# Smoothing rows by a small DMA and DVE shuffles, x of all tiles loaded first, and new orders for all engines

## The chip, the cores and the metric

The kernel runs on the 8 NeuronCores of one Trainium2 chip. Each core handles 4 of the 32 batches; nothing is exchanged between cores. The metric is device time in microseconds of the slowest core. Engines are called TensorE (PE in the profile; PEld is its weight load), VectorE (DVE), ScalarE (ACT), GpSimd (POOL) and SyncE (SP, which only issues DMAs here).

## The reference

The input x is 32 batches of 128 rows by 1024 columns, ctx_4096 the same shape.

```
x = x + softmax(layernorm(x) @ ctx.T) @ ctx                    # per batch, 128 x 128 scores
y = layernorm(x).bfloat16
q(v, inv): s = max(max|v*inv| / 127, 1e-8) per row;  round(v*inv / s), s
g = (q(y, inv_gate) @ w_gate.T) * s * s_wgate                  # 1024 -> 512
u = (q(y, inv_up)   @ w_up.T)   * s * s_wup
h = clip(silu(g) * u, -10, 10).bfloat16                        # 128 x 512
x = x + (q(h, inv_inter) @ w_down.T) * s * s_wdown             # 512 -> 1024
```

The smoothing vectors inv_gate and inv_up have 1024 entries each; every one of a tile's 128 rows is multiplied with the same vector.

## The kernel before

A tile is one batch, 128 rows on the 128 partitions; there are TILES = 4 per core, numbered 0 to 3. Every step is a pair stage:tile, such as y_made0:3 (left half of y of tile 3), and four tables written out by hand (DVE_ORDER, ACT_ORDER, POOL_ORDER, PE_ORDER) give each engine its list; an engine works through its list strictly in order, each step waiting on semaphores for its inputs (made, L224). A stage may be on different engines for different tiles. A fifth table, LOADS, is the order in which SP issues the DMAs of the inputs, all of them at the start; BUSY says how many filler matmuls on a constant tile TensorE does ahead of a step (stay_busy, L702).

Stages of one tile: x_stats0/1 and x_mean (L542, L548, DVE), x_rstd (POOL, three small instructions, L424 to L428), x_centred (L244 on DVE, L452 on ACT), x_turned0/1 (TensorE, 4 transposes each, L713), x_t_kept0/1 (PSUM to SBUF, L458 on ACT), scored (L726, needs the transposed context ctx_t), row_max (L560), exp_bias (L252), exp_made (L465), probs_turned and probs_t_kept (L732, L471), exp_inv (L566), attended0/1 (L741, needs ctx), y_made0/1 (L573, reads PSUM and x, sums up), y_mean (L259), y_squared (L477, ACT), y_var (L265), y_rstd (L434), y_normed (L272, bf16), smoothed_gate/up (L280, times the smoothing row), most_ (L581, row maximum), scale_ (L291), inverse_ (L588), rounded_ (L298 on POOL, L483 on ACT), q_turned_ (L756), q_kept_ (L593 on DVE, L489 on ACT), projected_gate/up (L786), gate_made (L603), silu_made (L500), up_made (L612), inter_made (L306), inter_clipped (L312), then smoothed_inter (L320), most, scale, inverse, rounded, turned and kept for inter, lowered0/1 (L803), down_scaled0/1 (L621), res_added0/1 (L326), and the store by SP (L393 to L397). Six steps "checked" look whether the weights are exact in bf16 (L510 on ACT, L634 on DVE); silu_loaded loads ACT's table for silu (L495). The second round that follows an inexact weight does not run here.

Constant rows lie copied on all 128 partitions: smooth_all (inv_gate and inv_up, 2048 columns) and other_all (s_gate, s_up, inv_inter, s_down). Before the change each is made by a DMA that reads the row 128 times, once per partition (L381), which is 512 KB for each of inv_gate, inv_up and s_down and 256 KB for the other three. One tile of x, of ctx or of ctx_t is 512 KB, half a weight matrix (w_gate:0, w_gate:1 and so on) 1024 KB. The first step of an engine that needs a row waits for its DMA (L279).

Single PSUM banks tie tiles together: scored:1 waits for probs_t_kept:0, attended0:1 for y_made0:0, projected_gate:1 for gate_made:0, lowered0:1 for down_scaled0:0. projected_gate and projected_up wait at their first tile for both halves of their weights (await_weights).

## Time and profile before

| what | value |
|---|---|
| median of 3 runs (lowest, highest) | 83.47 us (82.94, 84.59) |
| the profiled execution's own time | 82.45 us |
| its span on the slowest core, core 1 | 80.6 us |
| spans of the cores | 79.0 to 80.6 us |
| mean granted TensorE clock of the cores, of full speed | 0.942 to 0.982 |
| busy TensorE, DVE, ACT, POOL | 62.3, 57.0, 40.8, 47.4 us (77, 71, 51, 59% of the span) |
| HBM read, written | 14.94 MB, 2.10 MB |

The span goes from the first to the last instruction of one core; the rest of the profiled execution's time lies around it. All rows below are of core 1. Times are us from the span's start unless marked ns. A row's bracket [idle before <-releaser] says how long the engine was idle ahead of it and what ended that. "x2" is the number of instructions that a row puts together.

### The profile page before, as it was taken

To read this page: it belongs to the slowest core of one execution; us is meant where nothing else is said; L and a number is where in the kernel's file an instruction comes from. 1 tells how busy PE (TensorE), PEld (TensorE's weight loads), DVE (VectorE), ACT (ScalarE), POOL (GpSimd) and SP (SyncE) were. 2 spreads that over 40 slices of the span, in tenths; PEclk is the share of its full clock that TensorE was granted. 3 is DMA by queue.
4 is the path that set the end of the run, shared out by engine and by line. 5 is a ranking of instruction groups with operands and counts; after the bars stand their busy time and mean duration, and the time that the engine had idled before them with its cause. 6 is when DMAs were issued, how large, how long until landed. Compare 5 with 4: busy or idle time off the path is not lost.

```text
span 80.6 us, 1194 instructions; the slowest of 8 cores (79.0 to 80.6 us)
## 1 busy us (share of the span) xinstructions
PE 62.3 (77%) x388; PEld 40.4 (50%) x388; DVE 57.0 (71%) x119; ACT 40.8 (51%) x61; POOL 47.4 (59%) x57
## 2 busy tenths in 40 slices
PE   4999999599896989799259929995789889982000
PEld 4999894389646878194044315532344243330000
DVE  2280027604299899979799999896999799899200
ACT  6103121590426767788676932999795642600000
POOL 3033000507997169994969968999889339990000
PEclk9999999999999999999999999999999999999975
DMA  0979999999999998479999996100000000156940
GB/s 24 268 199 303 313 262 405 291 289 321 287 297 366 342 360 295 176 262 349 329 344 306 360 377 260 45 8 0 4 4 0 8 0 0 41 220 250 381 147 22
DMA packets 4329, 17.16 MB, mean 213 GB/s; under 512 B 480, under 2 KB 480, under 8 KB 3552
## 3 DMA queue, kind: packets, MB, share of 16 engines
q1 hardware_dynamic: 4320, 17.04, 63.9%
q8 instruction: 5, 0.08, 0.4%
q14 instruction: 4, 0.03, 0.2%
HBM read 14.94 MB, written 2.10 MB: 211 GB/s over the span
## 4 chain that ended last, share of the span: by engine, by line
DMA 24%; POOL 24%; DVE 15%; issue 9%; SPq 8%; PE 8%; ACT 4%; DVEq 1%; POOLq 0%
DMA xs<-x 24%; POOL contexts L280 5%; PE wide_ps L803 4%; POOL contexts L298 4%; DVE most L581 4%; DVE xs L621 4%; POOL inter_b L312 3%; PE wide_ps L741 2%; SPq L375 2%; POOL inter L298 2%; POOL x_rstd L426 2%; SPq L381 2%; POOL yb L272 2%; SPq L377 2%; DVE ys L573 2%
## 5 line engine op out<-in xcount | busy, mean ns | idle before, releaser
L280 POOL TENSOR_TENSOR contexts<-yb,smooth_all 128x1024 f32<-128x1024 bf16 x6 | 13.8, 2311 | 0.9 <-DVE yb L272 0.6
L581 DVE TENSOR_REDUCE most<-contexts 128x1 f32<-128x1024 f32 x8 | 9.6, 1204 | 1.1 <-POOL contexts L280 1.1
L786 PE MATMUL gate_ps<-w_f,q_gate_t 128*128 128x512 bf16 x32 | 7.9, 387 | 1.7 <-DVE q_gate_t L593 1.6
L803 PE MATMUL wide_ps<-w_f,qi_t 128*128 128x512 bf16 x32 | 8.2, 389 | 0.3 <-DVE xs L621 0.2
L726 PE MATMUL score_ps<-contexts,xnt 128*128 128x128 f32 x64 | 8.1, 279 | 0.5 <-ACT xnt L458 0.5
L542 DVE BATCH_NORM_STATS2 x_st<-xs 128x6 f32<-128x512 f32 x8 | 5.3, 687 | 4.2 <-DMA xs<-x 4.1
L424 POOL TENSOR_TENSOR x_var<-x_mv,eps 128x1 f32<-128x1 f32 x4 | 1.7, 421 | 11.1 <-DVE x_mv L548 11.1
L510 ACT ACTIVATE junk_act<-w_f 128x2048 bf16<-128x2048 uint16 x4 | 7.6, 1904 | 1.1 <-DMA w_f<-w_up 0.7
L458 ACT ACTIVATE xnt<-turn_ps 128x512 f32<-128x512 f32 x8 | 4.5, 596 | 7.2 <-PE turn_ps L713 7.2
L741 PE MATMUL wide_ps<-contexts,probs_t 128*128 128x512 f32 x16 | 7.8, 611 | 0.3 <-ACT probs_t L471 0.2
L726 PEld LDWEIGHTS score_ps<-contexts,xnt 128*128 128x128 f32 x64 | 7.4, 192 | 1.0 <-issue 1.0
L697 PE MATMUL score_ps<-warm 128*128 128x128 f32 x30 | 5.8, 384 | 1.0 <-DVE warm L532 1.0
L697 PEld LDWEIGHTS score_ps<-warm 128*128 128x128 f32 x30 | 5.7, 295 | 1.0 <-DVE warm L532 1.0
L621 DVE SCALAR_TENSOR_TENSOR xs<-wide_ps,q_scale,other_all 128x512 f32<-128x512 f32 x8 | 5.8, 739 | 0.2 <-PE wide_ps L803 0.2
L452 ACT ACTIVATE ys<-xs,x_mv 128x1024 f32<-128x1024 f32 x3 | 3.4, 1148 | 4.9 <-DVE x_mv L548 4.9
L713 PE MATMUL turn_ps<-ident,ys 128*128 128x128 f32 x32 | 4.4, 277 | 1.7 <-ACT ys L452 1.7
L483 ACT ACTIVATE contexts<-contexts,q_inv 128x1024 f32<-128x1024 f32 x4 | 4.6, 1148 | 2.4 <-DVE q_inv L588 2.4
L573 DVE SCALAR_TENSOR_TENSOR ys<-wide_ps,exp_inv,xs 128x512 f32<-128x512 f32 x8 | 5.8, 742 | 0.0
L786 PEld LDWEIGHTS gate_ps<-w_f,q_gate_t 128*128 128x128 bf16 x32 | 2.9, 96 | 5.7 <-issue 2.5
L326 POOL TENSOR_TENSOR xs<-xs,ys 128x512 f32<-128x512 f32 x4 | 5.4, 1391 | 0.0
L477 ACT ACTIVATE yb<-ys,y_neg_mean 128x1024 bf16<-128x1024 f32 x4 | 4.6, 1149 | 1.6 <-POOL y_neg_mean L259 1.6
L434 POOL TENSOR_TENSOR y_rstd<-y_var,minus_half 128x1 f32<-128x1 f32 x4 | 2.2, 556 | 5.2 <-DVE y_var L265 5.0
(87 smaller groups left out, 129.8 us busy)
## 6 DMA issues: line engine op xcount, KB each, us to landing
contexts<-ctx_t SPq DMA_DIRECT2D x4, 512.0 KB, 13.7
contexts<-ctx SPq DMA_DIRECT2D x4, 512.0 KB, 15.1
w_f<-w_gate SPq DMA_DIRECT2D x2, 1024.0 KB, 23.1
w_f<-w_up SPq DMA_DIRECT2D x2, 1024.0 KB, 26.3
w_f<-w_down SPq DMA_DIRECT2D x2, 1024.0 KB, 25.8
xs<-x SPq DMA_DIRECT2D x3, 512.0 KB, 15.9
out<-xs SPq DMA_DIRECT2D x3, 512.0 KB, 3.5
smooth_all<-smooth_rows SPq DMA_DIRECT2D x2, 512.0 KB, 12.9
```

Of the source, the lines that this page charges most:

```text
L280: eng.tensor_tensor(smooth[which][:, t, :], yb[:, t, :], inv[which], ALU.mult).then_inc(signal("smoothed_" + NAMES[which], n), 1)
L326: eng.tensor_tensor(res[:, t, half(h)], res[:, t, half(h)], ys[:, t, half(h)], ALU.add).then_inc(signal(f"res_added{h}", n), 1)
L510: act.activation(junk_act[:], w_low16[:, which, c * CHECK:(c + 1) * CHECK, 0], ACT.Copy, accum_out=w_low[:, i:i + 1]).then_inc(checked["ac ...
L542: dve.bn_stats(x_st[:, t, 6 * h:6 * h + 6], xs[:, t, half(h)]).then_inc(signal(f"x_stats{h}", n), 1)
L573: dve.scalar_tensor_tensor(out=ys[:, t, half(h)], in0=wide_ps[h][:], scalar=exp_inv[:, t, :], in1=xs[:, t, half(h)], op0=ALU.mult, op1=ALU ...
L581: dve.tensor_reduce(most[:, t, which:which + 1], quantised(which, t), AX_X, ALU.max, apply_absolute_value=True).then_inc(signal("most_" + ...
L621: dve.scalar_tensor_tensor(out=res[:, t, half(h)], in0=wide_ps[h][:], scalar=q_scale[:, t, DOWN:DOWN + 1], in1=s_down[:, half(h)], op0=ALU ...
L697: pe.matmul(warm_ps, warm[:], warm[:], start=True, stop=True)
L726: last = pe.matmul(scores, xnt[:, t, c, :], cts[:, t, c, :], start=(c == 0), stop=(c == DC - 1))
L741: pe.matmul(wide_ps[h][:], probs_t[:, t, :], cs[:, t, half(h)], start=True, stop=True).then_inc(signal(f"attended{h}", n), 1)
L786: last = pe.matmul(ps[:], q_t[which][:, t, c, :], weight(part, which, c * I, (c + 1) * I), start=(part == 0 and c == 0), stop=(part == par ...
L803: last = pe.matmul(wide_ps[h][:], qi_t[:, t, c, :], weight(part, DOWN, lo, lo + HALF), start=(part == 0 and c == 0), stop=(part == parts - ...
```

## The change

The smoothing rows no longer come by a 128-fold DMA. DVE clears smooth_all at the very start; SP then loads the 2048 columns into partitions 0, 32, 64 and 96 alone (32 KB); four DVE steps, row_spread0 to 3, each shuffle 512 columns so that each group of 32 partitions gets its first partition's row. The first smoothing of an engine waits for the two pieces of its row. The other rows still come by DMA. The order of the loads is new, with x of all tiles among the first eight and s_up ahead of most contexts. All four engine lists are new, with stages moved between engines, and so is the table of filler matmuls (26 in place of 32). The helper made now counts a stage's signals in the order of the list, so that tiles may come in any order.

Moved onto DVE: x_centred:1 and :3, x_t_kept0:0, y_mean:0, :1 and :3, y_var:2 and :3, smoothed_up:1, smoothed_inter:0, rounded_inter:1, inter_clipped:2, q_kept_up:2, q_kept_inter:0, scale_up:1, scale_gate:2, scale_up:3, scale_inter:0 and :2, besides the clear and the shuffles. Off DVE: checked:1 and :2, exp_bias:1 and :3, y_normed:1, smoothed_gate:1, smoothed_inter:1, inter_made:0, q_kept_up:3, q_kept_inter:1, res_added1:2, scale_gate:0 and :1, scale_up:2. ACT takes rounded_gate:0 and :2, rounded_up:0, rounded_inter:0, checked:1 and :2, q_kept_inter:1 and q_kept_up:3, and gives x_centred:1 and :3, x_t_kept0:0, rounded_inter:1, q_kept_up:2 and q_kept_inter:0. POOL has 36 steps in place of 43.

The diff, without the old lists of ACT, POOL and TensorE:

```diff
--- before.py
+++ after.py
@@ -31,52 +31,51 @@
 
 
 LOADS = """
-x0_half:0 x0_half:1 ctx_t:0 ctx:0 x:1 ctx_t:1 ctx:1 inv_gate:0 inv_up:0 x:2 ctx_t:2 ctx:2 x:3 ctx_t:3 ctx:3
-w_gate:0 w_gate:1 s_gate:0 w_up:0 w_up:1 s_up:0 inv_inter:0 s_down:0 w_down:0 w_down:1
+x0_half:1 x0_half:0 ctx_t:0 x:1 ctx:0 x:2 ctx_t:1 x:3 s_up:0 ctx:1 ctx_t:2 smooth_rows:0 ctx_t:3 ctx:2 ctx:3
+w_gate:0 s_gate:0 w_up:1 w_gate:1 w_up:0 w_down:1 w_down:0 s_down:0 inv_inter:0
 """
 BUSY = """
-scored:0:3 probs_turned:0:6 attended0:0:2 scored:1:3 probs_turned:1:6 attended0:1:2 x_turned0:2:2 scored:2:3
-x_turned1:3:5
+scored:0:4 x_turned0:1:6 attended0:2:2 q_turned_gate:0:7 attended1:3:4 q_turned_up:2:3
 """
 LAST_HALVES = (0, 1)
 DVE_ORDER = """
-x_stats0:0 x_stats1:0 x_mean:0 x_centred:0 row_max:0 exp_bias:0 x_stats0:1 exp_inv:0 x_stats1:1 x_mean:1
-y_made0:0 y_made1:0 y_var:0 row_max:1 exp_bias:1 exp_inv:1 x_stats1:2 x_stats0:2 x_mean:2 most_up:0 y_made0:1
-y_made1:1 most_gate:0 x_stats1:3 x_stats0:3 y_var:1 scale_gate:0 x_mean:3 inverse_gate:0 scale_up:0 row_max:2
-inverse_up:0 exp_bias:2 y_normed:1 smoothed_gate:1 exp_inv:2 q_kept_gate:0 most_gate:1 y_made1:2 scale_gate:1
-inverse_gate:1 y_made0:2 most_up:1 checked:1 inverse_up:1 row_max:3 exp_bias:3 y_normed:2 exp_inv:3 gate_made:0
-checked:2 y_made0:3 most_gate:2 y_made1:3 q_kept_gate:1 inverse_gate:2 most_up:2 up_made:0 scale_up:2
-inter_made:0 inverse_up:2 gate_made:1 smoothed_gate:3 up_made:1 most_gate:3 scale_gate:3 inverse_gate:3
-most_up:3 gate_made:2 inverse_up:3 most_inter:0 up_made:2 q_kept_gate:3 inverse_inter:0 inter_made:2
-smoothed_inter:1 q_kept_up:3 checks_summed:0 most_inter:1 gate_made:3 scale_inter:1 most_inter:2 inverse_inter:1
-up_made:3 inverse_inter:2 inter_made:3 q_kept_inter:1 inter_clipped:3 judged:0 down_scaled1:0 down_scaled0:0
-most_inter:3 down_scaled1:1 scale_inter:3 inverse_inter:3 down_scaled0:1 down_scaled1:2 res_added1:2
-down_scaled0:2 down_scaled1:3 res_added0:2 down_scaled0:3 res_added1:3 res_added0:3
+x_stats1:0 x_stats0:0 x_mean:0 x_centred:0 x_t_kept0:0 x_stats1:1 x_stats0:1 row_max:0 x_mean:1 exp_bias:0
+x_centred:1 exp_inv:0 x_stats0:2 x_stats1:2 x_mean:2 y_made0:0 x_stats1:3 x_stats0:3 row_max:1 x_mean:3
+x_centred:3 y_made1:0 exp_inv:1 y_mean:0 row_spread3:0 row_spread1:0 y_var:0 row_spread0:0 row_spread2:0
+row_max:2 exp_bias:2 y_made0:1 exp_inv:2 y_made1:1 y_mean:1 most_gate:0 y_made0:2 y_var:1 y_made1:2 most_up:0
+inverse_gate:0 scale_up:0 row_max:3 inverse_up:0 smoothed_up:1 most_up:1 q_kept_gate:0 exp_inv:3 scale_up:1
+y_var:2 inverse_up:1 most_gate:1 y_made1:3 y_normed:2 inverse_gate:1 y_made0:3 y_mean:3 gate_made:0 most_gate:2
+q_kept_gate:1 scale_gate:2 y_var:3 inverse_gate:2 most_up:2 up_made:0 smoothed_gate:3 inverse_up:2 most_gate:3
+gate_made:1 scale_gate:3 up_made:1 inverse_gate:3 most_up:3 q_kept_up:2 smoothed_inter:0 scale_up:3 most_inter:0
+inverse_up:3 scale_inter:0 gate_made:2 inverse_inter:0 up_made:2 q_kept_gate:3 q_kept_inter:0 inter_made:2
+most_inter:1 inter_clipped:2 scale_inter:1 gate_made:3 inverse_inter:1 rounded_inter:1 most_inter:2 up_made:3
+scale_inter:2 inter_made:3 inverse_inter:2 inter_clipped:3 checks_summed:0 down_scaled1:0 judged:0
+down_scaled0:0 most_inter:3 down_scaled1:1 scale_inter:3 inverse_inter:3 down_scaled0:1 down_scaled1:2
+down_scaled0:2 res_added0:2 down_scaled1:3 down_scaled0:3 res_added1:3 res_added0:3
 """
 ACT_ORDER = """
...
+x_t_kept1:0 exp_made:0 x_t_kept0:1 probs_t_kept:0 x_t_kept1:1 x_centred:2 x_t_kept1:2 exp_made:1 x_t_kept0:2
+probs_t_kept:1 y_squared:0 x_t_kept0:3 x_t_kept1:3 exp_made:2 probs_t_kept:2 y_squared:1 checked:0
+rounded_gate:0 exp_made:3 silu_loaded:0 y_squared:2 probs_t_kept:3 rounded_up:0 checked:3 q_kept_up:0
+rounded_gate:1 y_squared:3 checked:2 rounded_gate:2 q_kept_up:1 silu_made:0 rounded_up:2 q_kept_gate:2 checked:4
+silu_made:1 rounded_gate:3 rounded_up:3 rounded_inter:0 silu_made:2 q_kept_up:3 checked:5 silu_made:3 checked:1
+q_kept_inter:1 rounded_inter:2 q_kept_inter:2 rounded_inter:3 q_kept_inter:3
 """
 POOL_ORDER = """
...
+x_rstd:0 x_rstd:1 x_rstd:2 exp_bias:1 x_rstd:3 y_rstd:0 y_normed:0 smoothed_gate:0 smoothed_up:0 scale_gate:0
+y_rstd:1 y_mean:2 y_normed:1 exp_bias:3 smoothed_gate:1 y_rstd:2 rounded_up:1 scale_gate:1 smoothed_gate:2
+smoothed_up:2 y_rstd:3 y_normed:3 scale_up:2 smoothed_up:3 inter_made:0 inter_clipped:0 inter_made:1
+inter_clipped:1 smoothed_inter:1 smoothed_inter:2 smoothed_inter:3 res_added1:0 res_added0:0 res_added1:1
+res_added0:1 res_added1:2
 """
 PE_ORDER = """
...
+x_turned1:0 x_turned0:0 scored:0 x_turned0:1 probs_turned:0 x_turned1:1 attended0:0 scored:1 x_turned1:2
+attended1:0 x_turned0:2 probs_turned:1 x_turned1:3 x_turned0:3 scored:2 attended0:1 attended1:1 probs_turned:2
+attended0:2 attended1:2 scored:3 q_turned_gate:0 probs_turned:3 attended1:3 attended0:3 q_turned_up:0
+projected_gate:0 q_turned_up:1 q_turned_gate:1 projected_up:0 projected_gate:1 q_turned_gate:2 projected_up:1
+q_turned_up:2 projected_gate:2 projected_up:2 q_turned_gate:3 q_turned_up:3 q_turned_inter:0 projected_gate:3
+projected_up:3 lowered1:0 q_turned_inter:1 lowered0:0 flag_summed:0 q_turned_inter:2 lowered1:1 lowered0:1
+lowered1:2 q_turned_inter:3 lowered0:2 lowered1:3 lowered0:3
 """
 
 
@@ -111,8 +110,8 @@
     CHECK = WHALF
     CHECKS = 3 * WCOLS // CHECK
     SPLIT = 2048
-    SMOOTH_ROWS = {"inv_gate": (0, D), "inv_up": (D, 2 * D)}
-    ROWS = SMOOTH_ROWS | {"s_gate": (0, I), "s_up": (I, 2 * I), "inv_inter": (2 * I, 3 * I), "s_down": (3 * I, 3 * I + D)}
+    SMOOTH_PIECES = {"gate": (0, 1), "up": (2, 3)}
+    ROWS = {"s_gate": (0, I), "s_up": (I, 2 * I), "inv_inter": (2 * I, 3 * I), "s_down": (3 * I, 3 * I + D)}
 
     with ExitStack() as stack:
         def sb(name, shape, dt=F32):
@@ -202,6 +201,7 @@
         ct_in = [sem(f"ct_in{t}") for t in range(LAID_OUT)]
         w_in = [[sem(f"w_{n}_in{c}") for c in range(2)] for n in ("gate", "up", "down")]
         row_in = {k: sem(f"row_{k}_in") for k in ROWS}
+        smooth_cleared, smooth_rows_in = sem("smooth_cleared"), sem("smooth_rows_in")
         warm_made, consts_made, ident_made = sem("warm_made"), sem("consts_made"), sem("ident_made")
         checked = {"act": sem("w_checked_act"), "dve": sem("w_checked_dve")}
         w_low_added, w_flag_summed, w_flag_made = sem("w_low_added"), sem("w_flag_summed"), sem("w_flag_made")
@@ -224,7 +224,9 @@
         def made(stage, n):
 
             at, (again, t) = where[stage], divmod(n, TILES)
-            same = [k for k in range(TILES) if at.get(k) == at[t]]
+            same = sorted(at_tile for at_tile in at if at[at_tile] == at[t])
+            if not again:
+                same = [k for s, k in ORDERS[at[t]] if s == stage]
             return signal(stage, n), again * len(same) + same.index(t) + 1
 
         def first_here(stage, n):
@@ -275,7 +277,8 @@
         def smooth_y(eng, n, which):
             t = n % TILES
             if first_here("smoothed_" + NAMES[which], n):
-                eng.wait_ge(row_in["inv_" + NAMES[which]], 16)
+                for k in SMOOTH_PIECES[NAMES[which]]:
+                    eng.wait_ge(*made(f"row_spread{k}", 0))
             eng.wait_ge(*made("y_normed", n))
             eng.tensor_tensor(smooth[which][:, t, :], yb[:, t, :], inv[which],
                               ALU.mult).then_inc(signal("smoothed_" + NAMES[which], n), 1)
@@ -375,10 +378,12 @@
                     sp.dma_start(cs[:, t, :], ctx[t]).then_inc(c_in[t], 16)
                 if kind == "ctx_t":
                     sp.dma_start(cts[:, t, :, :], ctx_t[t]).then_inc(ct_in[t], 16)
+                if kind == "smooth_rows":
+                    sp.wait_ge(smooth_cleared, 1)
+                    sp.dma_start(smooth_all[0:P:32, :], smooth_rows.partition_broadcast(P // 32)).then_inc(smooth_rows_in, 16)
                 if kind in ROWS:
                     lo, hi = ROWS[kind]
-                    to, of = (smooth_all, smooth_rows) if kind in SMOOTH_ROWS else (other_all, other_rows)
-                    sp.dma_start(to[:, lo:hi], of[:, lo:hi].partition_broadcast(P)).then_inc(row_in[kind], 16)
+                    sp.dma_start(other_all[:, lo:hi], other_rows[:, lo:hi].partition_broadcast(P)).then_inc(row_in[kind], 16)
                 for which, weights in enumerate(("w_gate", "w_up", "w_down")):
                     if kind == weights:
                         cols = slice(t * WHALF, (t + 1) * WHALF)
@@ -422,9 +427,9 @@
                 t = n % TILES
                 pool.wait_ge(*made("x_mean", n))
                 pool.tensor_tensor(x_var[:, t, :], x_mv[:, t, 1:2], eps[:], ALU.add).then_inc(x_var_done, 1)
-                pool.wait_ge(x_var_done, n + 1)
+                pool.wait_ge(x_var_done, made("x_rstd", n)[1])
                 pool.tensor_tensor(x_rstd[:, t, :], x_var[:, t, :], minus_half[:], ALU.pow).then_inc(x_pow_done, 1)
-                pool.wait_ge(x_pow_done, n + 1)
+                pool.wait_ge(x_pow_done, made("x_rstd", n)[1])
                 pool.tensor_scalar(x_neg_rstd[:, t, :], x_rstd[:, t, :], -1.0, 0.0,
                                    ALU.mult, ALU.add).then_inc(signal("x_rstd", n), 1)
 
@@ -530,6 +535,7 @@
         @block.vector
         def _(dve):
             dve.memset(warm[:], 1.0).then_inc(warm_made, 1)
+            dve.memset(smooth_all[:], 0.0).then_inc(smooth_cleared, 1)
             dve.memset(minus_half[:], -0.5).then_inc(consts_made, 1)
             dve.memset(eps[:], LN_EPS).then_inc(consts_made, 1)
             dve.memset(ones[:], 1.0).then_inc(consts_made, 1)
@@ -552,6 +558,12 @@
                 dve.wait_ge(*made(f"x_turned{h}", n))
                 dve.tensor_copy(xnt[:, t, h * m:(h + 1) * m, :], turn_ps[h][:].rearrange(
                     "p (c q) -> p c q", c=m)).then_inc(signal(f"x_t_kept{h}", n), 1)
+
+            def spread_row(k):
+
+                piece = smooth_all[:, k * HALF:(k + 1) * HALF]
+                dve.wait_ge(smooth_rows_in, 16)
+                dve.stream_shuffle(piece, piece, [0] * 32).then_inc(signal(f"row_spread{k}", 0), 1)
 
             def row_max(n):
 
@@ -605,7 +617,7 @@
 
             def up_out(n):
                 t = n % TILES
-                if n == 0:
+                if first_here("up_made", n):
                     dve.wait_ge(row_in["s_up"], 16)
                 dve.wait_ge(*made("projected_up", n))
                 dve.wait_ge(*made("scale_up", n % TILES))
@@ -669,6 +681,7 @@
             step = both(dve) | {
                 "x_stats0": lambda n: stats_x(n, 0), "x_stats1": lambda n: stats_x(n, 1), "x_mean": mean_x,
                 "x_t_kept0": lambda n: keep_x_t(n, 0), "x_t_kept1": lambda n: keep_x_t(n, 1),
+                **{f"row_spread{k}": lambda _, k=k: spread_row(k) for k in range(4)},
                 "row_max": row_max, "exp_inv": inverse_sum,
                 "y_made0": lambda n: add_attention(n, 0), "y_made1": lambda n: add_attention(n, 1),
                 "most_gate": lambda n: most_of(n, GATE), "most_up": lambda n: most_of(n, UP),
@@ -778,7 +791,7 @@
                     elif n == 1:
                         pe.wait_ge(*made("probs_t_kept", TILES - 1))
                 stay_busy("projected_" + NAMES[which], n, ps)
-                if n == 0:
+                if first_here("projected_" + NAMES[which], n):
                     await_weights(which)
                 pe.wait_ge(*made("q_kept_" + NAMES[which], t))
                 for part in range(parts):
```

## Rows read from the trace of the kernel before

**Rows 1.** Windows: stretch, length, busy PE PEld DVE ACT POOL, clock, DMA share, GB/s

```profile
0.00:22.00 22.00, 19.33 (x129) 17.21 (x130) 7.44 (x23) 7.59 (x15) 6.50 (x16) 1.00 0.90 269
27.40:69.50 42.10, 35.03 (x219) 18.71 (x218) 39.02 (x79) 29.66 (x42) 34.08 (x35) 1.00 0.49 172
45.00:75.00 30.00, 23.92 (x136) 10.32 (x134) 28.07 (x55) 17.05 (x22) 22.84 (x23) 1.00 0.26 103
```

**Rows 2.** Chain of waits that ended last: start us, duration us, what

```profile
7.74 19.63 DMA xs<-x
...
75.00 0.02 DVE xs L326
```

**Rows 3.** DVE in order of time, up to 28 us: start us, duration us

```profile
0.83 0.17 DVE L532 MEMSET warm<- 128x128 f32 x1 [0.83 <-PEq L858]
...
3.45 1.46 DVE L542 BATCH_NORM_STATS2 x_st<-xs 128x6 f32<-128x512 f32 x2 [1.73 <-DMA xs<-x]
...
10.66 0.29 DVE L560 TENSOR_REDUCE row_top<-score_ps 128x1 f32<-128x128 f32 x1 [4.64 <-PE score_ps L726]
...
12.43 0.69 DVE L542 BATCH_NORM_STATS2 x_st<-xs 128x6 f32<-128x512 f32 x1 [1.29 <-DMA xs<-x]
...
22.11 1.29 DVE L542 BATCH_NORM_STATS2 x_st<-xs 128x6 f32<-128x512 f32 x2 [0.91 <-DMA xs<-x]
...
27.39 1.29 DVE L542 BATCH_NORM_STATS2 x_st<-xs 128x6 f32<-128x512 f32 x2 [0.21 <-DMA xs<-x]
```

**Rows 4.** ACT in order of time, 32 to 46 us

```profile
32.88 1.91 ACT L510 ACTIVATE junk_act<-w_f 128x2048 bf16<-128x2048 uint16 x1 [0.44 <-DMA w_f<-w_gate]
...
39.91 1.28 ACT L495 ACT_TABLE_LOAD   x1
...
44.24 1.91 ACT L510 ACTIVATE junk_act<-w_f 128x2048 bf16<-128x2048 uint16 x1 [0.65 <-DMA w_f<-w_up]
```

**Rows 5.** TensorE in order of time, 34 to 45 us

```profile
34.72 2.00 PE L726 MATMUL score_ps<-contexts,xnt 128*128 128x128 f32 x16
...
41.72 1.95 PE L741 MATMUL wide_ps<-contexts,probs_t 128*128 128x512 f32 x4 [0.21 <-ACT probs_t L471]
...
44.31 1.97 PE L786 MATMUL up_ps<-w_f,q_up_t 128*128 128x512 bf16 x8 [0.19 <-issue]
```

**Rows 6.** The tile smooth_all: DMA issues (durations ns), and landings

```profile
L381 SPq DMA_DIRECT2D smooth_all<-smooth_rows x2: 673/728/782, 4.6 to 5.3; - x2
...
DMA to landing us min/median/max: 11.6/12.9/14.1
```

**Rows 7.** DVE in order of time, 39 to 49 us

```profile
39.68 1.62 DVE L272 TENSOR_SCALAR yb<-ys,y_neg_mean,y_rstd 128x1024 bf16<-128x1024 f32 x1 [0.37 <-POOL y_rstd L434]
...
41.94 2.68 DVE L634 CUSTOM_DVE_ANT_0 junk_dve<-w_f 128x1024 bf16<-128x1024 uint16 x1
...
46.35 0.73 DVE L573 SCALAR_TENSOR_TENSOR ys<-wide_ps,exp_inv,xs 128x512 f32<-128x512 f32 x1
...
47.01 0.68 DVE L593 TENSOR_SCALAR q_gate_t<-q_gate_ps 128x1024 bf16<-128x1024 int16 x1
...
47.69 1.19 DVE L581 TENSOR_REDUCE most<-contexts 128x1 f32<-128x1024 f32 x1
```

**Rows 8.** POOL in order of time, 28 to 72 us

```profile
28.82 0.55 POOL L434 TENSOR_TENSOR y_rstd<-y_var,minus_half 128x1 f32<-128x1 f32 x1 [2.33 <-DVE y_var L265]
...
31.14 1.63 POOL L426 TENSOR_TENSOR x_rstd<-x_var,minus_half 128x1 f32<-128x1 f32 x1
...
53.21 2.15 POOL L280 TENSOR_TENSOR contexts<-yb,smooth_all 128x1024 f32<-128x1024 bf16 x1
...
66.92 5.45 POOL L326 TENSOR_TENSOR xs<-xs,ys 128x512 f32<-128x512 f32 x4
```

**Rows 9.** Page, costliest groups: busy us, mean ns | idle us before

```profile
L280 POOL TENSOR_TENSOR contexts<-yb,smooth_all 128x1024 f32<-128x1024 bf16 x6 | 13.8, 2311 | 0.9 <-DVE yb L272 0.6
...
L477 ACT ACTIVATE yb<-ys,y_neg_mean 128x1024 bf16<-128x1024 f32 x4 | 4.6, 1149 | 1.6 <-POOL y_neg_mean L259 1.6
```

19 lines of the change are left out of this document (removed).

## The prediction

> **What bounds the kernel now.** The page comes first (its busy times stand in the table of times above). The busy shares of the whole span say little: TensorE 77%, VectorE (DVE) 71%, GpSimd (POOL) 59%, ScalarE (ACT) 51%, no engine is full. The windows turn this into two stages [rows 1]. Up to 22.0 us DVE works 7.44 us and the DMA engines are 90% busy: the kernel waits for its loads. From 27.4 to 69.5 us DVE is busy 39.02 of 42.10 us: the kernel is then one long list of DVE instructions, with ACT at 29.66 and POOL at 34.08.
>
> The chain of waits shows the hand-over [rows 2]: its largest piece is the load of x's fourth tile, 19.63 us from 7.74 to 27.37, and the last instruction of DVE ends at 75.02. DVE in order of time has the same: it waits for x tile 1 until 12.43, for tile 2 until 22.11, for tile 3 until 27.39, and sits idle 4.64 us ahead of the first row maximum at 10.66 [rows 3]. ACT waits at 32.88 for the first half of the gate weights and at 44.24 for the up weights [rows 4], and TensorE starts the first up projection at 44.31, just behind them [rows 5].
>
> So two clocks count: when loads land, and how much of DVE's list is left then.
>
> **The loads.** I count them in units of 512 KB (0.524 MB). Before, the five landings known from waits have this many units asked for up to and with them: x1 4, x2 9, x3 12, w_gate:0 16, w_up:1 22.5. The times are 12.4, 22.1, 27.4, 32.9, 44.2 [rows 3, 4]. All 28.5 units are the 14.94 MB that the page counts as read from HBM. The two smoothing rows, copied to 128 partitions by DMA, are two of these units; the new small load is 32 KB, 0.06 of a unit. At the mean 269 GB/s of the first 22 us [rows 1] two units are 1.05 MB / 269 = 3.9 us of transfer, the gross saving for everything behind them. It is not the gain at every load, as x and s_up now stand ahead of others.
>
> By the new order the count is: x1 3, c0 4, x2 5, ct1 6, x3 7, c1 8.5, ct2 9.5, the smoothing rows 9.56, ct3 10.56, c2 11.56, w_gate:0 14.56, w_up:1 17.06, w_gate:1 19.06, w_up:0 21.06. Straight lines between the known landings give: x1 9.6 (between x0, 1 unit, whose second half is read at 4.1, and 12.4), c0 12.4, x2 14.3, ct1 16.3, x3 18.2 (9.2 us earlier), ct2 23.0, smoothing rows 23.1, ct3 24.9, c2 26.6, w_gate:0 30.9, w_up:1 34.7, w_gate:1 38.2, w_up:0 41.7 (2.5 us ahead of the 44.2 at which the up weights were whole). The rows that the smoothing needs land later than before, where they came 11.6 and 14.1 us after issues at 4.61 and 5.3, so by about 19.4 [rows 6].
>
> **The first stage, walked in the new orders** (durations from [rows 3 to 5, 7 to 9]). DVE clears 128x2048 at the start. The clear of 128x128 takes 0.17 us [rows 3], sixteen of it 2.7; one input of 1024 columns takes DVE 0.68 [rows 7], twice that 1.4. x0 comes at 3.45 and DVE is idle from 1.73 [rows 3], so I cost the clear at 0 (up to 0.5 us if it takes 2.7). DVE keeps half of the first turned x instead of ACT (0 on the path). Its list now has both statistics of x1 ahead of the first row maximum: 9.6 + 1.3 = 10.9 against 10.66, a loss of 0.3 us that x2 hides. Then x2's statistics end at 15.6, the first y_made0 at 16.5, x3's statistics at 19.5, x3 centred at 20.8, y_made1:0 at 21.5 (15.3 before), y_mean:0 21.7. Tile 0 is thus 6 us late. What is won: x of all tiles is centred and turned by 22 us, and what holds tile 2 is its transposed context. The four shuffles are no operation of this trace; the nearest rows are the 512-column statistics (0.65 each, [rows 3]) and the 512-column ys (0.73), with half of the 1024-column q_kept (0.34) and a 1024-column maximum (1.19) as bounds [rows 7]; I take the nearest, 4 x 0.67 = 2.7 us, between 1.4 and 4.8. DVE stands at them from 21.7 to 23.1 for the DMA and ends them, y_var:0 among them, at 25.9. Tile 0 goes on at POOL: y_rstd:0 25.2, y_normed:0 26.4, the two smoothings at 2.15 each [rows 8] 28.5 and 30.7, with DVE's maxima and scales of it done by 32.3. Nothing of DVE's is late by this alone but row_max:2, whose scores are there at 25.0 (ct2 23.0 + 1.9 us of matmuls [rows 5]): the shuffles cost 0.9 us.
>
> Then: row_max:2 26.1, exp 26.9, attended0:2 and 1:2 27.6 to 29.6, scored:3 31.6, where it ended at 36.7 before (start 34.72 + 2.00 [rows 5]). That is 5 us won. Part of it is given back on ACT, whose list is checked:0, rounded_gate:0, exp_made:3, the silu table (1.28 [rows 4]), y_squared:2, probs_t_kept:3. checked:0 waits for w_gate:0 (30.9) and ends at 33.0; rounded 34.1; exp 34.8; table 36.3; square 37.6; kept 37.9; rounded_up:0 39.0. TensorE: attended:3 37.9 to 39.9 (43.7 before [rows 5]), q_turned_up:0 40.5, projected_gate:0 42.4. DVE: y_normed:2 41.6, y_made0:3 42.4, where the last ys ended at 47.0 before [rows 7].
>
> **The second stage.** From gate_made:0 on, DVE's new list is, 56 instructions, costed at the spacing of back-to-back rows (0.66 to the next for a 0.73 in [rows 7]): 16 scalar_tensor_tensor out of PSUM (0.67) 10.7, 4 maxima of 1024 (1.11) 4.4, 4 of 512 (0.60) 2.4, one smoothing 1.15, 3 q_kept of 1024 (0.61) 1.8, one of 512 0.35, 2 products, one smoothing of 512 and 3 residual additions (0.61) 3.7, 2 clips and one rounding 0.9, and 18 small ones at 0.1, 1.8: 27.2 us, with 0.3 for gaps between unlike ones 27.5. From 42.5 that is 70.0. Waits come on top: DVE's idle time in 45 to 75 us was 1.9 us [rows 1]. I put 1.9 again, 0.5 for most_gate:2 behind smoothed_gate:2 (POOL, 41.6 to 43.7), and 1.1 for the end, where TensorE's lowered:2 and :3 and DVE's down_scaled release each other (POOL rounds no inter tile any more, ACT's q_kept_inter:1 stands behind two weight checks). End of DVE: 73.5 instead of 75.0.
>
> The other lists under this: DVE gives away two weight checks (one of them 2.68 us [rows 7]), one normalisation (1.62 [rows 7]) and one smoothing, and takes shuffles, roundings, two centrings and small steps: the total stays near 57 us. ACT gets the two checks (2 x 1.9 = 3.8) and three wide roundings (3.4, at the 1.15 of [rows 9]), loses two centrings and a half (2.9); from 27.4 us it had 12 us free, so only its order costs. POOL loses four roundings and gets a fifth residual addition: 65.6 + 5 x 1.36 [rows 8] = 72.4, hidden behind DVE's 73.5 by 1.1 us; if that cover goes, the store of tile 2 and those behind it in SP's queue are late. The store tail (75.0 to 80.6) is unchanged. TensorE has 26 filler matmuls instead of 32; the granted clock was 1.00 in every stretch to 75 us on this core [rows 1], and I cost their loss at 0.
>
> **The sum.** 75.0 - 73.5 = 1.5 us. Profiled execution 82.45 (span 80.6 and 1.85 around it) becomes 80.95. The median shown is 83.47, 1.0 above, so the prediction is 83.47 - 1.5 = 82.0 us, 1.8% less. A measurement of this kernel tells about 2% (1.7 us) from no change, so my own value is on its edge.
>
> **Rivals.**
> 1. More is won (79.7 us): the broadcast copies cost the rings more than their bytes, and behind w_gate:0 the loads run at 1.37 us a unit as between units 12 and 16, not at 1.74. Then w_gate:1 and w_up:0 land by 37 and 40, and the 5.1 us of scored:3 (36.7 against 31.6) are kept but for one table load of 1.3 us: 3.8, and 83.47 - 3.8 = 79.7. For it: the stretch with two broadcasts ran 1.93 us a unit, the one without 1.37. Against: the end would be 71.2, which leaves DVE's 27.5 us list from 42.5 only 1.2 us of waits.
> 2. No change (83.5): POOL and DVE hold each other. x_rstd took 1.63 us at 31.14 where y_rstd, the same power on one column, took 0.55 [rows 8]; POOL's six wide products have a mean of 2311 ns, and [rows 8] has one at 2.15 [rows 9]; a weight check on DVE took 2.68 us for 1024 columns, over twice a maximum of 1024 [rows 7]. My walk has POOL at undisturbed durations on the path smoothed_gate:2, smoothed_up:2, y_normed:3, smoothed_up:3, inter_made:0. Two such collisions (1.0 + 0.5) take the 1.5 us. The Trainium skill, SBUF — State Buffer (Who interferes with whom), has an exclusive lock for this: a DVE instruction with two SBUF inputs and a GpSimd one that reads SBUF block each other. By that rule the fewer POOL steps help only if pairs don't meet, which the new orders decide.
> 3. Slower (85.5): the loads set ACT's list back. checked:0 stands ahead of rounded_gate:0 and exp_made:3, and everything of tile 3 behind it. Every us by which w_gate:0 lands after 30.9 passes on to probs_t_kept:3. Up to 32.4 it eats the gain; if it lands at 34.4, 3.5 us late, the end is 77.0 and the time 85.5. For it: all of x, all contexts and s_up are asked for first, and the time from issue to landing had already grown to 19.63 us for x3 [rows 2]. Against: 14.56 units stand there where 16 stood and landed at 32.9, so even no gain at all in landing would cost only 0.5 us.
>
> That the change does not do what it says has no chance of its own: the traffic falls by 1 MB in any case.
>
> **Chances.** My forecast, 80.9 to 83.0, has 0.45; rival 1 0.18; rival 2 0.19; rival 3 0.18. Half of the forecast's cases (its edge is at 81.8) and rival 1 are faster by over 2%: 0.41. The rest of the forecast and rival 2 are within 2%: 0.41. Slower 0.18. The range goes from rival 1 to rival 3, and the bounds of the unknown costs lie inside it (the clear up to 0.5 us, the shuffles 1.3 less to 2.1 us more, most of which row_max:2 would pass on): 79.7 to 85.5. The likeliest case's own range is 80.9 to 83.0.
>
> **What would show it.** Right: DVE waits for x until 10, 14 and 18 us; waits some 1.4 us at the first shuffle, until 23; shuffles of 0.6 to 0.75 us; the third row maximum at 26; ACT's first weight check at 31; the fourth tile's last ys on DVE at 42 instead of 47; first up projection at 43 to 44; HBM read 13.9 MB; last DVE instruction at 73.5. Wrong: shuffles of over 1.2 us; DVE waiting at them past 25; up weights still at 44; idle time of DVE from 45 us on over 3.5 us; a granted clock clearly below 1.00 before 70 us.

## The result, and the profile after

The changed kernel takes 79.42 us (median of 10 runs, 77.79 to 80.61), the kernel before 83.14 (10 runs, 81.25 to 84.59); the ratio is 0.957 [0.9485, 0.9655]. A second measurement gave 79.69 us and 0.972 [0.9614, 0.9825]. The forecast was 82.0, the range 79.7 to 85.5: the time lies 0.3 us below the range, and the gain (3.7 us) is more than twice the 1.5 us that I had summed. Medians are over all executions; a ratio, with its 95% interval, compares only those in which no half of the chip ran slowed. The profiled execution took 78.42 us, with a span of 76.6 on its slowest core, 4; before it was 82.45 and 80.6 on core 1. Where the rows below are of core 1, they stand beside the rows of core 1 shown of before.

The page of after (core 4): busy time of each engine, and HBM traffic.

```profile
PE 59.1 (77%) x376; PEld 38.3 (50%) x376; DVE 60.7 (79%) x131; ACT 44.0 (57%) x65; POOL 42.1 (55%) x50
...
HBM read 13.93 MB, written 2.10 MB: 209 GB/s over the span
```

The windows of after, core 1 (columns as in [rows 1]):

```profile
0.00:22.00 22.00, 18.02 (x123) 15.96 (x124) 14.08 (x36) 8.11 (x17) 6.16 (x19) 1.00 0.87 266
22.00:45.00 23.00, 19.39 (x126) 12.54 (x126) 21.19 (x48) 18.64 (x29) 17.83 (x17) 1.00 0.98 322
45.00:70.10 25.10, 21.75 (x131) 10.14 (x129) 23.75 (x49) 17.37 (x22) 18.01 (x15) 1.00 0.21 81
```

The 1 MB is gone (13.93 MB read, not 14.94), and DVE does 14.08 us of its work in the first 22 us, where it did 7.44 [rows 1]. From 45 us to its end at 70.04 it idles 1.3 us (the window is 0.06 us longer). The granted clock is 1.00 on all eight cores up to 65 us; before, it fell to 0.66 or 0.67 in one stretch of 5 us between 40 and 50 us on five of them, though not on core 1. DVE is still what bounds the second stage, but the stage is shorter.

DVE of after, core 1, in order of time (start us, duration us), against [rows 3] and [rows 7]:

```profile
1.37 1.76 DVE L538 MEMSET smooth_all<- 128x2048 f32 x1 [0.38 <-issue]
...
6.30 0.69 DVE L548 BATCH_NORM_STATS2 x_st<-xs 128x6 f32<-128x512 f32 x1 [1.73 <-DMA xs<-x]
...
10.76 1.29 DVE L548 BATCH_NORM_STATS2 x_st<-xs 128x6 f32<-128x512 f32 x2 [0.79 <-DMA xs<-x]
...
14.34 1.28 DVE L548 BATCH_NORM_STATS2 x_st<-xs 128x6 f32<-128x512 f32 x2 [0.94 <-DMA xs<-x]
...
17.37 1.29 DVE L548 BATCH_NORM_STATS2 x_st<-xs 128x6 f32<-128x512 f32 x2 [0.42 <-DMA xs<-x]
...
21.17 0.01 DVE L566 LOAD_MASK_SELECT smooth_all<-smooth_all  x1 [0.42 <-DMA smooth_all<-smooth_rows]
21.17 0.72 DVE L566 STREAM_SHUFFLE smooth_all<-smooth_all 128x512 f32<-128x512 f32 x1
...
23.74 0.28 DVE L572 TENSOR_REDUCE row_top<-score_ps 128x1 f32<-128x128 f32 x1
...
30.75 0.28 DVE L572 TENSOR_REDUCE row_top<-score_ps 128x1 f32<-128x128 f32 x1
...
31.46 3.21 DVE L283 TENSOR_TENSOR contexts<-yb,smooth_all 128x1024 f32<-128x1024 bf16 x1 [0.36 <-POOL yb L274]
...
40.24 0.74 DVE L615 SCALAR_TENSOR_TENSOR gate<-gate_ps,q_scale,other_all 128x512 f32<-128x512 f32 x1
...
68.76 1.28 DVE L329 TENSOR_TENSOR xs<-xs,ys 128x512 f32<-128x512 f32 x2
```

x2 and x3 are there at 14.3 and 17.4 us, where they came at 22.1 and 27.4. The shuffles take 0.72 to 0.74 us each. The third and fourth row maxima stand at 23.7 and 30.8, the fourth tile's last ys at 39.3 (46.4 before), and DVE ends at 70.04 instead of 75.0. One row is new in kind: a smoothing of 3.21 us at 31.46 where the one at 45.65 takes 1.23.

ACT and TensorE of after, core 1, against [rows 4] and [rows 5]:

```profile
28.82 1.91 ACT L515 ACTIVATE junk_act<-w_f 128x2048 bf16<-128x2048 uint16 x1 [0.56 <-DMA w_f<-w_gate]
```

```profile
21.63 2.02 PE L739 MATMUL score_ps<-contexts,xnt 128*128 128x128 f32 x16 [0.67 <-issue]
...
41.19 1.97 PE L799 MATMUL up_ps<-w_f,q_up_t 128*128 128x512 bf16 x8
```

The first gate weights are there at 28.8 instead of 32.9, and no later row of ACT or TensorE waits for weights. The first up projection starts at 41.2 instead of 44.3.

One core is not the kernel: landings differ by 1 to 3 us between cores. So from here on I compare four marks as means over the eight cores, read from DVE's and ACT's order of time of each core: the fourth row maximum, ACT's first weight check, gate_made:0 and the end of DVE's last instruction.

| kernel | 4th row max | first weight check | gate_made:0 | DVE's end | gate_made:0 to end |
|---|---|---|---|---|---|
| before | 37.74 | 31.96 | 40.19 | 74.39 | 34.19 |
| changed | 30.69 | 29.20 | 40.50 | 70.11 | 29.60 |

The end comes 4.3 us earlier. gate_made:0, the first step that needs projected weights, does not come earlier at all; what DVE still has to do behind it takes 4.6 us less: it is busy 27.8 us there in the mean, where it was busy 31.5, and idle 1.8 instead of 2.7. The first row maximum comes 0.9 us later (11.9 for 11.0).

### The profile page after: what moved, and what is told of

It is laid out like the page before. It is cut to its first block, busy times and chain, and to the rows that moved or that the text cites. A ratio compares the mean times of both kernels' runs of the same rounds, so it can differ in the third digit from the quotient of the medians.

```text
span 76.6 us, 1181 instructions; the slowest of 8 cores (73.7 to 76.6 us)
## 1 busy us (share of the span) xinstructions
PE 59.1 (77%) x376; PEld 38.3 (50%) x376; DVE 60.7 (79%) x131; ACT 44.0 (57%) x65; POOL 42.1 (55%) x50
## 3 DMA queue, kind: packets, MB, share of 16 engines
HBM read 13.93 MB, written 2.10 MB: 209 GB/s over the span
## 4 chain that ended last, share of the span: by engine, by line
DVE 30%; PE 23%; ACT 12%; issue 12%; DMA 7%; POOL 7%; SPq 1%; DVEq 0%; POOLq 0%
PE score_ps L739 8%; DMA xs<-x 7%; DVE most L593 6%; DVE contexts L283 6%; POOL contexts L283 6%; ACT junk_act L515 5%; PE wide_ps L816 5%; DVE ys L585 4%; PE turn_ps L726 4%; DVE xs L633 3%; PE wide_ps L754 3%; DVE inter L624 2%; PE turn_ps L717 2%; DVE xs L329 2%; ACT inter L488 2%
## 5 line engine op out<-in xcount | busy, mean ns | idle before, releaser
L515 ACT ACTIVATE junk_act<-w_f 128x2048 bf16<-128x2048 uint16 x6 | 11.4, 1899 | 0.2 <-DMA w_f<-w_gate 0.2
L488 ACT ACTIVATE contexts<-contexts,q_inv 128x1024 f32<-128x1024 f32 x7 | 8.0, 1145 | 1.5 <-DVE q_inv L600 1.4
L429 POOL TENSOR_TENSOR x_var<-x_mv,eps 128x1 f32<-128x1 f32 x4 | 2.3, 584 | 10.7 <-DVE x_mv L554 10.7
L329 POOL TENSOR_TENSOR xs<-xs,ys 128x512 f32<-128x512 f32 x5 | 6.7, 1377 | 0.0
L323 POOL TENSOR_TENSOR inter<-inter_b,other_all 128x512 f32<-128x512 bf16 x3 | 3.5, 1167 | 4.8 <-DVE inter_b L315 4.6
L710 PE MATMUL score_ps<-warm 128*128 128x128 f32 x30 | 5.1, 346 | 1.0 <-DVE warm L537 1.0
L470 ACT ACTIVATE probs<-score_ps,exp_bias,x_neg_rstd 128x128 f32<-128x128 f32 x4 | 1.8, 454 | 6.7 <-DVE exp_bias L254 6.7
L726 PEld LDWEIGHTS turn_ps<-ident,ys 128*128 128x128 f32 x32 | 3.6, 140 | 3.7 <-issue 3.2
L710 PEld LDWEIGHTS score_ps<-warm 128*128 128x128 f32 x30 | 4.9, 259 | 1.0 <-DVE warm L537 1.0
```

Source lines behind the costliest of these rows:

```text
L329: eng.tensor_tensor(res[:, t, half(h)], res[:, t, half(h)], ys[:, t, half(h)], ALU.add).then_inc(signal(f"res_added{h}", n), 1)
L488: act.activation(rows, rows, ACT.Identity, bias=ROUND, scale=q_inv[:, t, which:which + 1]).then_inc(signal("rounded_" + NAMES[which], n), 1)
L515: act.activation(junk_act[:], w_low16[:, which, c * CHECK:(c + 1) * CHECK, 0], ACT.Copy, accum_out=w_low[:, i:i + 1]).then_inc(checked["ac ...
L710: pe.matmul(warm_ps, warm[:], warm[:], start=True, stop=True)
L726: last = pe.transpose(turn_ps[h][:, c * P:(c + 1) * P], xn[:, t, (h * m + c) * P:(h * m + c + 1) * P], ident[:])
```

## The experiments

Each edit is against the changed kernel unless it says otherwise. Two runs (the old order of the loads, and the doubled shuffles) have no interval; their medians are given. Marks and rows come from the one profiled execution of each run.

**The rows by the old DMA.** Everything new, but both smoothing rows come by one 128-fold DMA in the small load's place; no clear, no shuffles.

```diff
-                    sp.wait_ge(smooth_cleared, 1)
-                    sp.dma_start(smooth_all[0:P:32, :], smooth_rows.partition_broadcast(P // 32)).then_inc(smooth_rows_in, 16)
+                    sp.dma_start(smooth_all[:], smooth_rows.partition_broadcast(P)).then_inc(smooth_rows_in, 16)
```

> The changed kernel with one part undone: the two smoothing rows come by a DMA to all 128 partitions at the small DMA's place in the load order; no clear, no shuffles. All orders stay new. Theory TRAFFIC (the 1 MB less is what pays): everything behind these rows lands about 3.5 us later, the fourth row maximum at 34 instead of 30.7, time ratio to the kernel before 0.985 to 1.00. Theory ORDERS (the new lists and x early pay, the MB is hidden): the shuffles' 2.6 us of DVE come back, ratio 0.95 to 0.965.

82.25 us, ratio 0.9865 [0.9809, 0.992]. ACT on core 5:

```profile
33.24 1.91 ACT L511 ACTIVATE junk_act<-w_f 128x2048 bf16<-128x2048 uint16 x1 [2.69 <-DMA w_f<-w_gate]
```

The first weight check waits 2.69 us here and comes at 32.78 in the mean (29.20 with the small load); gate_made:0 and DVE's end follow by 4.1 and 3.5 us. The fourth row maximum is only 2.1 us late (32.8, where the first theory had 34); between it and gate_made:0 DVE now idles 4.4 us, for 0.7 in the changed kernel. So the small load is worth 3% in these orders by the first measurement of the changed kernel and 1.5% by the second. ACT's first check is where its absence arrives, as everything of tile 3 stands behind it; with the small load DVE's own list is what sets gate_made:0.

**The old order of the loads** under the new lists:

```diff
 LOADS = """
-x0_half:1 x0_half:0 ctx_t:0 x:1 ctx:0 x:2 ctx_t:1 x:3 s_up:0 ctx:1 ctx_t:2 smooth_rows:0 ctx_t:3 ctx:2 ctx:3
-w_gate:0 s_gate:0 w_up:1 w_gate:1 w_up:0 w_down:1 w_down:0 s_down:0 inv_inter:0
+x0_half:0 x0_half:1 ctx_t:0 ctx:0 x:1 ctx_t:1 ctx:1 smooth_rows:0 x:2 ctx_t:2 ctx:2 x:3 ctx_t:3 ctx:3
+w_gate:0 w_gate:1 s_gate:0 w_up:0 w_up:1 s_up:0 inv_inter:0 s_down:0 w_down:0 w_down:1
```

> The changed kernel with the load order of before (the small DMA stands where the two smoothing rows stood); engine lists new. Theory LOADS (x of all tiles early is needed): DVE, whose list has the statistics of tiles 1 to 3 ahead of the first rows of y, stands for x until about 24 us, the fourth row maximum comes at 35 to 36, ratio 0.99 to 1.01. Theory ORDERS (the division of work pays, wherever x lands): ratio 0.955 to 0.97.

85.18 us (82.55 to 85.74) against 83.41 (82.84 to 83.61). DVE on core 0, in an execution of 85.18 us, waits for x of three tiles in turn:

```profile
11.64 1.29 DVE L548 BATCH_NORM_STATS2 x_st<-xs 128x6 f32<-128x512 f32 x2 [2.79 <-DMA xs<-x]
...
16.63 1.29 DVE L548 BATCH_NORM_STATS2 x_st<-xs 128x6 f32<-128x512 f32 x2 [2.54 <-DMA xs<-x]
...
22.28 1.29 DVE L548 BATCH_NORM_STATS2 x_st<-xs 128x6 f32<-128x512 f32 x2 [3.39 <-DMA xs<-x]
```

The new lists put the statistics of x ahead of other work; without x early their gain is gone (the fourth row maximum is at 37.0, DVE's end at 76.2). That they cost more than they save is not shown, as two of the five executions took 82.55 and 82.97 us, no more than the kernel before.

**The new loads under the old lists** (small load, clear and shuffles too, but the lists of all four engines and the fillers as before; the shuffles stand around y_var:0).

> The loads of the change (small DMA, clear, shuffles ahead of y_var:0, new load order) with the engine lists and fillers of the kernel before. Theory LOADS: weights and x come as in the changed kernel, so most of the gain is here, ratio 0.965 to 0.98. Theory ORDERS: the old lists can't use the early x, shuffles stand for the small DMA until 21 us in the middle of tile 0 and tile 1, ratio 0.99 to 1.02.

87.17 us, 1.0286 [1.0202, 1.0371]. The old lists go tile by tile, need each tile's contexts before the next tile's x, and now get them late: the fourth row maximum is at 42.3 (37.7 before) in the profiled execution, the slowest of the four at 89.63 us. With the small load but the old order of loads the same lists have 0.975 (next run), so here it is the new load order that costs. Orders and loads only work as a pair.

**The small load alone:** the kernel before with the two row loads replaced by the small one, clear and shuffles; old order and lists.

```diff
-x0_half:0 x0_half:1 ctx_t:0 ctx:0 x:1 ctx_t:1 ctx:1 inv_gate:0 inv_up:0 x:2 ctx_t:2 ctx:2 x:3 ctx_t:3 ctx:3
+x0_half:0 x0_half:1 ctx_t:0 ctx:0 x:1 ctx_t:1 ctx:1 smooth_rows:0 x:2 ctx_t:2 ctx:2 x:3 ctx_t:3 ctx:3
```

> The kernel before with one part of the change: small DMA in place of the two rows, clear and four shuffles; load order and engine lists of before. Two units of 512 KB less stand ahead of x2: by my count x2 lands at 18, x3 at 24, the first gate weights at 30, the up weights at 40 to 41. Theory TRAFFIC: ratio 0.955 to 0.97 (3 us less). Theory ORDERS: the shuffles fill the 2.9 us in which DVE waited for y_squared:0, DVE's list behind is as long as it was and ends 1 us earlier, ratio 0.98 to 1.00.

81.52 us, 0.9752 [0.9674, 0.983]. A gain by itself, between the ranges of the two theories, although DVE gets four shuffles and a clear. But the stretch from first row maximum to DVE's end shrinks only to 62.1 us (63.4 before), although w_gate:0 lands 3.3 us earlier (28.7 for 31.9 in the mean, by its semaphore): the old lists use little of the time that the loads give back. Of the total, then: small load alone 0.975, all but the small load 0.987, both 0.957.

**No filler matmuls.**

> The changed kernel without the 26 filler matmuls that the order lists place (the 15 at the start stay). My sum costed fillers at 0. Theory CLOCK HOLDS: granted clock stays within 0.01 to 0.02 of 0.97 and the ratio stays at 0.95 to 0.965. Theory CLOCK FALLS: TensorE's idle gaps at 24 to 37 us lower the clock in the following stretch, first projections take up to twice 1.97 us, ratio 0.97 to 1.00.

79.95 us, 0.977 [0.9673, 0.9867]: 2% is lost against the first measurement of the changed kernel, half a per cent against the second, whose interval overlaps. The mean span of a core, over all executions, is 76.5 us, where it is 75.4 in both measurements of the changed kernel. A window of core 4 (the number ahead of the last two is the granted clock):

```profile
25.00:40.00 15.00, 9.32 (x44) 5.26 (x43) 14.04 (x30) 10.71 (x16) 10.50 (x12) 0.77 0.98 314
```

The granted clock falls to 0.69 to 0.77 of full speed (2.4 GHz; the lower level is 1.2) in this stretch on cores 0, 2, 4, 5 and 6, in which TensorE was busy 9 to 10 of 15 us; gate_made:0 slips from 40.5 to 42.8. The rows are of the slowest execution (81.69 us), but the lower clock is in all five: 0.93 in the mean over the span, 0.97 in the changed kernel. The 26 fillers do their work; that there are 26 and not 32 cost nothing seen.

**Each shuffle twice:**

```diff
+                dve.stream_shuffle(piece, piece, [0] * 32).then_inc(spread_once, 1)
+                spread_done[0] += 1
+                dve.wait_ge(spread_once, spread_done[0])
                 dve.stream_shuffle(piece, piece, [0] * 32).then_inc(signal(f"row_spread{k}", 0), 1)
```

> The changed kernel with each of the four shuffles made twice (same result, 2.6 us more DVE work at 21 to 24 us). My step: the third row maximum stands right behind the shuffles and passes on all that they cost, so row_max:2 moves from 23.6 to 26.2 and DVE's end by 2.6 us less what waits further on absorb (1.5 at most): ratio 0.97 to 0.99. Rival: the early stage has slack behind the shuffles (scores of tile 2 and 3 late anyway, ACT's weight check at 29), and the ratio stays at 0.955 to 0.965.

82.48 us (82.03 to 83.13) against 81.92. DVE on core 1, just behind the shuffles:

```profile
26.52 0.28 DVE L578 TENSOR_REDUCE row_top<-score_ps 128x1 f32<-128x128 f32 x1
26.83 1.22 DVE L255 TENSOR_TENSOR exp_bias<-row_top,x_neg_rstd 128x1 f32<-128x1 f32 x1
```

The doubles add 3.1 us to the list (5.7 us for 2.6). In the means the fourth row maximum is 4.3 us late and DVE's end 3.8: DVE's time here is all on the path, and my range of 0.97 to 0.99 for the ratio (1.007 by the medians) was missed to the high side. More was passed on than added because the next step, a product on one column, now fell into POOL's smoothing and took 1.2 us on every core, where seven of eight had at most 0.46.

**Two weight checks back on DVE** (checked:1 behind y_mean:3, checked:2 behind gate_made:0, and both out of ACT's list):

```diff
-y_var:2 inverse_up:1 most_gate:1 y_made1:3 y_normed:2 inverse_gate:1 y_made0:3 y_mean:3 gate_made:0 most_gate:2
+y_var:2 inverse_up:1 most_gate:1 y_made1:3 y_normed:2 inverse_gate:1 y_made0:3 y_mean:3 checked:1 gate_made:0 checked:2 most_gate:2
```

> The changed kernel with two of the six weight checks back on DVE, as in the kernel before: checked:1 ahead of gate_made:0, checked:2 behind it; ACT has two checks (3.8 us) less. Theory DVE BOUND (from 30 us on DVE's list sets the end): 2 x 1.2 us more, 0.6 of it in the wait ahead of most_gate:2, so DVE ends 1.5 to 2 us later, ratio 0.975 to 0.985. Rival ACT BOUND (ACT's list sets when tile 0 to 2 are quantised): ACT is freed at 41.6 and 58.3, end the same or earlier, ratio 0.945 to 0.96.

84.0 us, 1.0262 [1.0126, 1.0398]; DVE ends 5.3 us later. The first two rows are DVE of core 1; ACT and POOL of core 1 stand below.

```profile
40.59 2.42 DVE L647 CUSTOM_DVE_ANT_0 junk_dve<-w_f 128x1024 bf16<-128x1024 uint16 x1
...
43.60 2.49 DVE L647 CUSTOM_DVE_ANT_0 junk_dve<-w_f 128x1024 bf16<-128x1024 uint16 x1
```

```profile
48.12 1.15 ACT L489 ACTIVATE contexts<-contexts,q_inv 128x1024 f32<-128x1024 f32 x1 [6.04 <-DVE q_inv L601]
```

```profile
39.77 5.23 POOL L284 TENSOR_TENSOR contexts<-yb,smooth_all 128x1024 f32<-128x1024 bf16 x2 [0.66 <-DVE yb L275]
```

The checks cost 4.9 us in DVE's list, and all of it arrives at the end: they take 2.4 and 2.5 us while POOL's pair of smoothings runs beside them (5.23 us for two, 4.26 in the changed kernel), and ACT waits 6.04 us for DVE. I had expected 1.5 to 2 (0.975 to 0.985): a miss by my own cost of a check, 1.2 us each.

**The checks moved in the kernel before:** checked:1 and checked:2 from DVE to ACT behind checked:3 and y_squared:3, nothing else; and the same with the small load.

```diff
-q_kept_up:1 checked:3 y_squared:3 rounded_up:2 q_kept_gate:2 checked:4 q_kept_up:2 rounded_gate:3 silu_made:1
+q_kept_up:1 checked:3 checked:1 y_squared:3 checked:2 rounded_up:2 q_kept_gate:2 checked:4 q_kept_up:2 rounded_gate:3 silu_made:1
```

> The kernel before with one part of the new lists: the two weight checks of DVE are made by ACT. e8 lost 5 us with them back on DVE. Theory CHECKS (that move is most of what the new lists bring): DVE has 1.2 and 2.7 us less on its chain, DVE ends 2.5 to 3.5 us earlier, ratio 0.96 to 0.975. Rival INTERLOCKED (only all orders together bring it; the old lists wait for ACT's quantisation instead): ratio 0.985 to 1.00.

> The kernel before with the small DMA, clear and shuffles (e4, 0.975) and the two checks on ACT (e12), load order and all other lists as before. If the two add up: 0.94 to 0.95, as the whole change. If the lists are interlocked: 0.965 to 0.975, and early x with the rest of the new lists brings the remaining 1 to 2 per cent.

84.23 us, 1.0159 [0.9968, 1.0349] alone; 80.29 us, 0.9739 [0.961, 0.9868] with the small load, which by itself had 0.9752. The waits of the first, core 5, 40 to 75 us (us in total, times, longest):

```profile
POOL y_var L265 <- ACT yb L477: 3.4, 1, 3.4
DVE contexts L280 <- POOL yb L272: 2.8, 1, 2.8
```

Alone its interval includes no change, and I had expected 0.985 to 1.00 at the worst. Neither of the two waits is there on core 5 of the kernel before, whose wait of DVE for POOL at this step is 0.4 us. In the old lists the checks displace ACT's squares, POOL waits for ACT and DVE for POOL. So the 5 us of the run before is not the worth of a move alone; it is worth that in lists in which ACT has room just there. I tried one place only.

**A plain megabyte ahead of the weights:** w_down:1 behind the small load.

```diff
-x0_half:1 x0_half:0 ctx_t:0 x:1 ctx:0 x:2 ctx_t:1 x:3 s_up:0 ctx:1 ctx_t:2 smooth_rows:0 ctx_t:3 ctx:2 ctx:3
-w_gate:0 s_gate:0 w_up:1 w_gate:1 w_up:0 w_down:1 w_down:0 s_down:0 inv_inter:0
+x0_half:1 x0_half:0 ctx_t:0 x:1 ctx:0 x:2 ctx_t:1 x:3 s_up:0 ctx:1 ctx_t:2 smooth_rows:0 w_down:1 ctx_t:3 ctx:2 ctx:3
+w_gate:0 s_gate:0 w_up:1 w_gate:1 w_up:0 w_down:0 s_down:0 inv_inter:0
```

> The changed kernel with one load moved: half of the down weights (1 MB, a plain load) right behind the small DMA, where e1 has its 1 MB of rows copied 128 times. e1's first gate weights were waited for until 32.8 us (mean of 8 cores), those of the changed kernel until 29.2. Theory BYTES (a copied row costs as its bytes): 32.3 to 33.0 here too, ratio 0.975 to 0.99. Theory COPIES COST MORE: 31.5 to 32.2, at the 1.53 us for 512 KB that the plain loads ran at.

81.8 us, 0.9863 [0.9694, 1.0032]. The first weight check comes at 32.73 in the mean, with the copied rows in its place it came at 32.78. A megabyte of copied rows costs the loads behind it what a megabyte of anything costs.

**The collision taken apart:** q_kept_gate:0, whose input is in PSUM, ahead of smoothed_up:1.

```diff
-inverse_gate:0 scale_up:0 row_max:3 inverse_up:0 smoothed_up:1 most_up:1 q_kept_gate:0 exp_inv:3 scale_up:1
+inverse_gate:0 scale_up:0 row_max:3 inverse_up:0 q_kept_gate:0 smoothed_up:1 most_up:1 exp_inv:3 scale_up:1
```

and the same with exp_bias as a multiplication by a per-partition scalar:

```diff
-            eng.tensor_tensor(exp_bias[:, t, :], row_top[:, t, :], x_neg_rstd[:, t, :],
+            eng.tensor_scalar(exp_bias[:, t, :], row_top[:, t, :], x_neg_rstd[:, t, :], None,
```

> The changed kernel with one DVE step moved: q_kept_gate:0 ahead of smoothed_up:1 and its maximum. In the changed kernel smoothed_up:1 takes 3.21 us on DVE (1.23 elsewhere) while POOL makes smoothed_gate:1. Theory LOCK (the DVE product can't run while POOL's runs): q_kept_gate:0 runs under POOL's 2.15 us and costs nothing, DVE's product starts later and takes 1.3 to 2.6 us, all behind it is 0.6 us earlier: ratio 0.945 to 0.955. Rival: the 3.21 us have another cause (operands, PSUM, late input), the product keeps 3.2 us wherever it starts and the time is the same or 0.6 us longer: 0.957 to 0.965.

> The changed kernel with the step moved as in e9, and exp_bias computed from one tensor and a per-partition scalar instead of from two tensors. On some cores of the changed kernel and of e7 exp_bias:2 on DVE takes 1.2 to 2.0 us where 0.16 is common, while POOL makes the first two smoothings. Theory LOCK (two SBUF inputs on DVE against POOL): exp_bias:2 takes under 0.3 us on every core and the fourth row maximum comes at 30 to 31 on all of them; ratio 0.935 to 0.95. Rival (the wait is in something else, such as reading what POOL wrote just before): exp_bias:2 still takes 1.2 to 2.0 us on some cores, ratio as e9, 0.945 to 0.955.

78.14 us, 0.9457 [0.9314, 0.96], and 79.48 us, 0.9551 [0.9378, 0.9723]. DVE of core 1, of the first and then of the second:

```profile
34.00 0.69 DVE L606 TENSOR_SCALAR q_gate_t<-q_gate_ps 128x1024 bf16<-128x1024 int16 x1 [1.71 <-PE q_gate_ps L770]
34.61 1.28 DVE L284 TENSOR_TENSOR contexts<-yb,smooth_all 128x1024 f32<-128x1024 bf16 x1
```

```profile
25.38 0.21 DVE L255 TENSOR_SCALAR exp_bias<-row_top,x_neg_rstd 128x1 f32<-128x1 f32 x1
```

The smoothing takes 1.28 us instead of 3.21, but most of the 1.9 us turns into a wait of 1.71 us ahead of q_kept_gate:0. exp_bias takes 0.21 us on all eight cores, yet the ratio is not the 0.935 to 0.95 that I had expected of it. Both once more, with the changed kernel in the same set of runs, five rounds each:

> The changed kernel itself, as the measure for the two beside it: ratio 0.95 to 0.965, DVE ends at 70 us on most cores.

> The kernel of e9 again, in one call with the changed kernel. If the hold of smoothed_up:1 is on the path: 0.5 us from the fourth row maximum to DVE's end, 0.6 per cent under a1_changed_again. If waits further on absorb it: the same time.

> The kernel of e10 again, in one call with the changed kernel. If the holds of exp_bias:2, which fall on one core or another, set the slowest core: 1 to 2 per cent under a1_changed_again. If late loads of one core set it: no more than 0.6 per cent under it.

Changed kernel 79.69 us, 0.9719 [0.9614, 0.9825]; with the swap 77.65 us, 0.9464 [0.9359, 0.957]; with both 78.81 us, 0.9549 [0.943, 0.9668]. The swap alone is the best version found: twice at 0.946, and its interval lies below the changed kernel's of the same set, though it overlaps that of the first measurement (0.957). The second edit adds nothing that can be told. The 2.0 us between the medians overstate the swap. From the fourth row maximum to DVE's end the eight cores need 38.99 us in the mean instead of 39.29. The profiled executions differ by 0.5 us (77.53 for 78.02), the shortest ones by 1.3 (76.71 for 78.02), and the mean span of a core over all six executions by 0.6 (74.8 for 75.4), which is the 0.5 us that I had expected. The rest of the 2.0 us is by how much the slowest single core of an execution fell behind the others, and that the swap changes this is not shown.

## Why the prediction missed

**The mechanism held.** x early, 1 MB less in front of the weights, and DVE's list as the bound behind them. None of the marks that I had named for "wrong" came. Of those for "right" the waits for x (10.8, 14.3 and 17.4 us) and the length of the shuffles stand about where I put them; the wait ahead of the shuffles was 0.4 us and not 1.4, and from the first shuffle on all came 2 to 3.5 us earlier than named. The undo runs show that the small load and the pair of orders and loads both carry weight. What failed is the size of two terms.

**Term one, the landings (and with them the 42.5 us for gate_made:0).** I drew straight lines between the landings of one core. The line from x3 to w_gate:0 rose by 5.5 us for four units, 1.37 a unit, and on it w_gate:0, 1.44 units earlier in the queue, came only 2.0 us earlier, at 30.9. On core 1 it came at 28.8, and this miss of 2.1 us has two parts. 1.3 us is where core 1 stood among the eight: its first weight check was 0.9 us behind their mean before (32.88 for 31.96) and 0.4 us ahead of it after (28.82 for 29.20). The other 0.8 us is the slope: in the means w_gate:0 came 2.76 us earlier, 1.9 us a unit, and other runs say nearly the same (3.6 and 3.5 us for about 2 units with a megabyte put back, 1.8 a unit; 3.3 us for 1.94 units with the small load alone, 1.7). A line through the means of the eight cores would not have told this. In the kernel before, x3's semaphore has its landing at 26.1 in the mean and w_gate:0's at 31.9: 1.47 a unit. Why units taken out ahead of a load move it by more than the landings around it are apart is open.

The small load and ct2 were early too, at or before 21.2 and 21.6 for my 23.1 and 23.0. By the semaphores of the eight cores they landed at 20.7 and 21.0 in the mean. By the Trainium skill, DMA: Bandwidth & Descriptors (Rules for kernel authors), the small load would be on at most four engines. The trace agrees: on core 1 its semaphore moves once about 1 us after the issue and then four times from 20.9 to 21.1 us, where the semaphore of another load moves sixteen times. It landed 0.4 us ahead of ct2, which was asked for just before it; that its few partitions gained more than this is not shown.

This ran through the walk unchanged: row_max:2 at 23.7 for 26.1, row_max:3 at 30.8 for 32.8, gate_made:0 at 40.2 for 42.5. That is 2.3 us. From row_max:3 to gate_made:0 DVE idled 0.4 us on core 1, so there it was its own list that passed the time on.

**Term two, the waits behind gate_made:0.** My list of 27.5 us and 3.5 us of waits gave 31.0; core 1 needed 29.8, of which it was busy 27.8 and idle 2.0. The list was right to 0.3 us. The wait for most_gate:2 was 0.63 us, about as I had it (0.5). What failed is the share that I carried over from before and the one for the end, 1.9 and 1.1 us: from 45 us on DVE idles 1.3 in all [rows 1 has 1.93 in 30]. Together that is 1.2 us less.

**How the sum closes.** Forecast gain 1.5, plus 2.3 and 1.2, is 5.0 us at DVE's end on core 1 (75.02 to 70.04). The slowest core is now core 4, where DVE ends 1.6 us later, at 71.67; from there to the end of the span it is 4.9 us, where it was 5.6 on core 1 (0.6 less, though I had left the store tail as it was). 5.0 - 1.6 + 0.6 = 4.0, and the profiled executions differ by 4.03. So the walk of core 1 was further off than the time itself: that the slowest core ended 1.6 us behind core 1 took back a good part of it, and this was no term of my sum.

**The edits that I costed right.** The four shuffles (0.64 us apart for my 0.67). The fillers, at nothing. The clear took 1.76 us, between my bounds, and delayed nothing that x0's second half did not delay more. POOL's residual additions stayed under DVE's end.

**What I had not seen.** x0's second half is read at 6.0 to 6.8 us on five of eight cores, where before no core read it later than 5.2. That, with x1's statistics ahead of it, is the 0.9 us at the first row maximum (I had 0.3). The rest of the walk hid it, as I had said of the 0.3. It is not the clear but goes with the new order of loads: by its semaphore the later half of x0 landed at 6.3 to 7.0 us on four cores of the run without a clear (the rows by the old DMA), and by 5.0 us on every core of the new lists under the old order of loads, which have the clear. DVE's total is not near 57 us either, as I had it, but 60.7 on core 4, where two holds described below make 3.8 of it.

**The rivals.** The first had nearly the time, 79.7, and its reason wrong: copied rows do not cost more than their bytes (32.78 and 32.73 us for the first weight check). The second has a real mechanism: DVE and POOL hold each other, and the changed kernel has more of it than I allowed, 2.0 us in one smoothing and up to 1.8 in exp_bias on core 4. These rows show it, DVE and then POOL of core 1 (DVE's 3.21 us at 31.46 stand in the section on the result) and DVE of core 4:

```profile
45.65 1.23 DVE L283 TENSOR_TENSOR contexts<-yb,smooth_all 128x1024 f32<-128x1024 bf16 x1
```

```profile
31.43 2.15 POOL L283 TENSOR_TENSOR contexts<-yb,smooth_all 128x1024 f32<-128x1024 bf16 x1
...
45.69 3.21 POOL L283 TENSOR_TENSOR contexts<-yb,smooth_all 128x1024 f32<-128x1024 bf16 x1
```

```profile
24.59 1.99 DVE L254 TENSOR_TENSOR exp_bias<-row_top,x_neg_rstd 128x1 f32<-128x1 f32 x1
```

POOL's smoothing starts 0.03 us before DVE's of 3.21 us and takes its usual 2.15; DVE's then ends 1.1 us behind it, its own 1.2 us of work all but whole. At 45.65 it is the other way round: DVE starts 0.04 us ahead and takes 1.23, and POOL's product takes 3.21. The run with the rows by the old DMA has the first pair turned round too. Its rows, DVE and POOL of core 1:

```profile
34.66 1.23 DVE L280 TENSOR_TENSOR contexts<-yb,smooth_all 128x1024 f32<-128x1024 bf16 x1
```

```profile
34.69 3.20 POOL L280 TENSOR_TENSOR contexts<-yb,smooth_all 128x1024 f32<-128x1024 bf16 x1
```

So whichever of the two starts first takes its usual time, and the other is held. These holds did not eat the gain. DVE gave up two checks, of which one had paid the same toll (2.68 us [rows 7]; the other, at 37.41, took 1.22), and in the new lists both would pay it (2.4 and 2.5). The Trainium skill, SBUF — State Buffer (Who interferes with whom), calls this an exclusive lock on a shared pair of ports: a DVE instruction with two SBUF inputs contends with a GpSimd one that reads SBUF, and one with at most one SBUF input does not, outside the modes that use both ports; the trace agrees, with 3.21 against 1.23 us, and with exp_bias at 0.21 us once its second input is a scalar operand. The third rival never came near: w_gate:0 was early, not late.

**Open.** Why a unit ahead of a load costs it 1.7 to 1.9 us when the landings around it are 1.4 to 1.5 apart; whether two checks could be placed on ACT in the old lists without loss; what in the new order of loads makes x0's second half late; what the other moves of the lists are worth, as only the two checks and one swap were tried one by one; whether the clock that fell before on five cores was part of their time.

## What to carry to other kernels

Read landings on all cores before drawing a line through them: here 1.3 us of the miss was only where the profiled core stood among the eight. And do not take the spacing of two landings for what a unit ahead of them costs; put a megabyte in or take it out and measure. A load order and the engines' orders are one edit: here the new loads alone lost 3%, the new lists alone gained nothing that can be told, and together they gave a gain. When an engine is the bound, look at which of its two-input steps stand beside another engine's long product. Moving one of them by a place gave the shortest times here, though its worth is some 0.6 us.

## What the hardware showed that I had not expected

- With all eight cores loading, a unit of 512 KB ahead of the first gate weights moved them by 1.7 to 1.9 us, whether it is weights or one row copied to 128 partitions.
- Of two wide products, one on DVE and one on POOL, that started 0.02 to 0.04 us apart, the first took its usual time (1.23 or 2.15 us) and the second 3.2.
- A product on one column (0.16 us at its shortest) took 1.2 us on every core in the run with doubled shuffles, and 1.99 on core 4 of the changed kernel, while POOL multiplied two wide tiles. With a scalar operand it took 0.21.
- A weight check on DVE, which reads two halves of an SBUF tile, took 2.4 to 2.5 us beside POOL's products, and slowed those as well: 5.23 us for a pair that takes 4.26.
- Two identical measurements of the changed kernel gave ratios of 0.957 and 0.972, with intervals that overlap, so some 1.5% must be allowed for when two sets of runs are compared. The mean span of a core was 75.4 us in both.
